# The reciprocal standard deviations of the first half: stored straight from their columns instead of turned and copied, and used three steps later

## The chip, the cores and the metric

One core of a Trainium2 chip (trn2). The metric is the device time in microseconds of one execution of the whole kernel; lower is better.

## The reference, cut to what matters

```
# x: (16, 64, 128) -> 1024 tokens of 128 features; 8 experts, 256 hidden; routing weights ctx and indices itok: 64 choices per token
ln(x) = (x - mean) / sqrt(var + 1e-5)                      # over the 128 features
h     = relu(ln(x) @ proj_in[e].T)          for every expert e
o[e]  = h @ proj_out[e].T
gate[e] = sum over the choices k of ctx[k] * (itok[k] == e)
x = x + sum over e of gate[e] * o[e]
x = x + (silu(ln(x) @ wg.T) * (ln(x) @ wu.T)) @ wd.T       # 384 hidden, int weights / 127
```

## The kernel before, in words

The 1024 tokens lie as columns (128 features on the partitions, tokens along the free dimension) and are worked on in two halves of 512. Each half goes through the eight experts, so there are 16 steps `n` (0 to 7 are the first half, 8 to 15 the second). A step has two hidden blocks of 128, so there are 32 blocks `m`. Every fp32 product is three TensorE products of rounded numbers: high part by high part (L877), the weights' low part by the high part (L878), and the high part of the weights by the low part of the data (L881). `hid` is the first product, `outp` the second; second products run three blocks behind the first ones (`LAG`). After the 16 steps the feed-forward part runs in four quarters of 256 tokens.

Around the matmuls:

- ScalarE takes relu and the high part of each hidden block (`hh`, L525) and copies gates (`gbc`, L519).
- VectorE makes the low part (`hl`, L697), the routing masks (L690) and the product of an expert's output with its gate (`gated`, L708, two buffers).
- GpSimd adds `gated` to `acc` once per step (`accumulate`, L385), computes the low parts of the weights (for the feed-forward weights `lo_ffn`, L364, three blocks), and raises the variances to the power -1/2 (`reciprocal_root`, L370). In the last two steps GpSimd adds only the right 256 columns and VectorE the left 256 (L719).

The order of the work on each engine is written out by hand, as a list that each engine works off in order, with semaphores between the engines.

The first half enters its experts only centred, not divided by its standard deviation: the products are linear up to the relu and the factor is positive, so the sum can be multiplied by 1/std afterwards. That needs 1/std of the 512 tokens of the first half twice. For the second layer norm it is wanted as a column per token (`rescale_turned`, L616, which reads `rstd` straight). For the residual it is wanted along the free dimension, the same on all partitions, and this is the path of the change: `reciprocal_root(1)` puts it into `rstd[:, 0:4]` (token on the partition, four tiles of 128 tokens in four columns); TensorE turns it (`turn_rstd`, L830) into a 4 x 128 corner of the PSUM bank `tr_ps`; ScalarE copies that to `rows` (`copy_rows`, L513); SyncE's queue stores `rows` to `rstd_dram` (L309), waits for it, and loads it back onto all 128 partitions as `rstd_bc` (L311); GpSimd multiplies (`rescale_sum`, L389) and adds x (`add_x`, L393) into `scaled`. `scaled` is read only near the end, when GpSimd adds it to the first two quarters of the result (`add_rest`, L403).

GpSimd's list around the change, before: step 9: accumulate, rescale_sum, reciprocal_root(2); step 10: accumulate, add_x; steps 11, 12, 13: lo_ffn, accumulate; step 14: accumulate of the right columns; step 15: the same, after VectorE's last `gated`.

Who waits for GpSimd's sums: `gated` of step n overwrites the buffer that step n-2 read (L706); VectorE's addition of the left columns in step 14 waits for GpSimd's sum of step 13; TensorE's turn of the last two tiles of the first quarter pair (`turn_y(LN2 + 2)`, L859 into `gate_ps`) waits for GpSimd's sum of step 15 (`acc_done`, 15).

Of the kernel before, what the change touches and what calls it, by code (L numbers as in the profile page):

```python
# [5 lines left out]
def xattn_ffn_program(  # L6
# [31 lines left out]
    ALU = mybir.AluOpType  # L38
    ACT = mybir.ActivationFunctionType

    P = 128
    E = w_experts.shape[1]
# [5 lines left out]
    TPH = N // P  # L48
# [30 lines left out]
    with ExitStack() as ctx:  # L79
        def sb(name, shape, dt=f32):  # L80
            return ctx.enter_context(nc.sbuf_tensor(name, shape, dt))
# [4 lines left out]
        def sem(name):  # L86
            return ctx.enter_context(nc.semaphore(name))
# [4 lines left out]
        acc = sb("acc", [P, T])  # L92
# [5 lines left out]
        ident = sb("ident", [P, P])  # L98
# [9 lines left out]
        rstd = sb("rstd", [P, 2 * TILES])  # L108
# [11 lines left out]
        chl = sb("chl", [P, T], f32r)  # L120
        named = sb("named", [P, N])
        scaled = sb("scaled", [P, N])
        rows = sb("rows", [TPH, P])
        rstd_bc = sb("rstd_bc", [P, N])
        y_tok = sb("y_tok", [P, TPH, P])
        rstd_dram = nc.dram_tensor("rstd_dram", [TPH, P], f32, kind="Internal").ap()
# [15 lines left out]
        tr_ps = bank("tr_ps")  # L142
# [6 lines left out]
        ids_in = [sem(f"ids_in{h}") for h in range(HALVES)]  # L149
        we_in = [sem(f"we_in{e}") for e in range(E)]  # L150
        wf_in = sem("wf_in")
        rstd_turned = sem("rstd_turned")
        rows_ready = sem("rows_ready")
        rows_out = sem("rows_out")
        rstd_in = sem("rstd_in")
        zero_ready = sem("zero_ready")
        zeroed = sem("zeroed")
# [15 lines left out]
        nl_ready = sem("nl_ready")  # L173
# [40 lines left out]
        def half(t, h):  # L214
            return t[:, h * N:(h + 1) * N]
# [55 lines left out]
        @block.sync  # L271
        def _(sp):
            def load_weights_of_choices(h):
                sp.dma_start(half(cw, h), half(ctx_kt, h)).then_inc(cw_in[h], 16)

            def load_choices(h):
                sp.dma_start(half(ids, h), half(ids_kt, h)).then_inc(ids_in[h], 16)

            def load_expert(e):
                sp.dma_start(we[:, e, :], w_experts[:, e, :]).then_inc(we_in[e], 16)  # L280

            def load_part(e, i):
                c = slice(i * CH * P, (i + 1) * CH * P)
                sp.dma_start(we[:, e, c], w_experts[:, e, c]).then_inc(we_part_in[e][i], 16)

            def load_tokens(h):
                c = slice(h * TPH, (h + 1) * TPH)
                sp.dma_start(xt[:, c, :], x_tok[:, c, :]).then_inc(xt_in[h], 16)

            for q in range(2):  # L290
                sp.dma_start(quarter(xf, q), quarter(x_feat, q)).then_inc(xf_in[q], 16)
            load_part(0, 1)
            load_part(1, 1)
            load_weights_of_choices(0)
            load_expert(2)
            load_expert(3)
            load_choices(0)
            load_tokens(1)
            load_expert(4)
            load_tokens(0)  # L300
            for e in range(5, E):
                load_expert(e)
            load_weights_of_choices(1)
            load_choices(1)
            sp.dma_start(wf[:, :], w_ffn).then_inc(wf_in, 16)
            sp.dma_start(half(xf, 1), half(x_feat, 1)).then_inc(xf_in[2], 16)

            sp.wait_ge(rows_ready, 1)
            sp.dma_start(rstd_dram[:, :], rows[:, :]).then_inc(rows_out, 16)  # L309
            sp.wait_ge(rows_out, 16)  # L310
            sp.dma_start(rstd_bc[:, :], rstd_dram.rearrange("t p -> (t p)").partition_broadcast(P)).then_inc(rstd_in, 16)  # L311
            for q in range(QUARTERS):
                if q < QUARTERS - 2:
                    sp.wait_ge(res_ready, q + 1)
                else:
                    sp.wait_ge(res_last, q - QUARTERS + 3)
                sp.dma_start(quarter(out_feat, q), quarter(res, q)).then_inc(stored, 16)
            sp.wait_ge(stored, 16 * QUARTERS)

        @block.gpsimd  # L320
        def _(pool):
# [38 lines left out]
            def lo_ffn(b):  # L360
                pool.wait_ge(w_float, b + 1)
                pool.wait_ge(w_hi, E - 2 + b + 1)
                c = ffn_block(b)
                nc.gpsimd.tensor_tensor(wfl[:, c], wff[:, c], wfh[:, c].bitcast(f32),  # L364
                                        ALU.subtract).then_inc(w_lo, 1)
# [59 lines left out]
            for n in range(1, STEPS - 1):  # L425
                if n + 4 < E:
                    lo_expert(n + 4)
                if n == 1:
                    reciprocal_root(0)
                if E + 3 <= n < E + 6:  # L430
                    lo_ffn(n - E - 3)

                accumulate(n, slice(0, N) if n < STEPS - 2 else slice(Q, N))
                if n == E + 1:
                    rescale_sum()
                if n == E + 2:
                    add_x()
                if n == ROUTING_AT:
                    lo_routing(1)
                if n == ROUTING_AT + 1:  # L440
                    reciprocal_root(1)
                    mask_in_two(MASK_BY_POOL)
                if n == E + 1:
                    reciprocal_root(LN2)
# [12 lines left out]
        def _(act):  # L457
# [50 lines left out]
                act.wait_ge(centred, q + 1)  # L508
                nc.scalar.activation(quarter(nh, q), centred_bank(q)[:, 0:Q], ACT.Copy).then_inc(nh_ready, 1)

            def copy_rows():
                act.wait_ge(rstd_turned, 1)
                nc.scalar.activation(rows[:, :], tr_ps[0:TPH, 0:P], ACT.Copy).then_inc(rows_ready, 1)  # L513

            def gate_copy(n):
                act.wait_ge(gate_done, n + 1)
                if n >= 2:
# [36 lines left out]
            for m in range(M):  # L554
                n = m // CH

                if m == 15:
                    hi_norm(0)
                if m == 31:
                    hi_norm(LN2)  # L560
                hi_hidden(m)
                if m == 2 * E + 3:
                    copy_rows()
                if m == CH * E - 1:
                    show_choices(1)
                if 10 <= m < 10 + TPH:
                    normalise(0, m - 10)
                if 26 <= m < 26 + TPH:
                    normalise(LN2, m - 26)
                if m == 5:  # L570
                    gate_copy(0)
                if m in HI_AT:
                    hi_expert(2 + HI_AT.index(m))
                if m % CH:
                    if E - 1 <= n < E + 2:
                        float_ffn(n + 1 - E)
                else:
                    if n >= 3:
                        gate_copy(n - 2)
                    if n == ROUTING_AT:  # L580
                        hi_routing(1)
                    if E <= n < E + 3:
                        hi_ffn(n - E)
# [25 lines left out]
        def _(dve):  # L609
# [98 lines left out]
                nc.vector.tensor_tensor(dst, step_sum(n, c), gbc[:, n % 2, c],  # L708
                                        ALU.mult).then_inc(gated_ready, 1)

            def rescale_sum():
                dve.wait_ge(acc_done, E - 1)
                dve.wait_ge(rstd_spread, 1)
                nc.vector.tensor_tensor(scaled[:, :], tr_ps[:, :], half(acc, 0), ALU.mult).then_inc(sum_rescaled, 1)

            def accumulate(n, c):

                a = half(acc, n // E)[:, c]
# [89 lines left out]
        def _(pe):  # L808
# [14 lines left out]
                nc.tensor.matmul(centred_bank(q)[:, 0:Q], centre[:, :], quarter(xf, q),  # L823
                                 start=True, stop=True).then_inc(centred, 1)

            def turn_rstd():

                pe.wait_ge(rstd_ready, 2)
                pe.wait_ge(nl_ready, 3)
                nc.tensor.transpose(tr_ps[0:TPH, 0:P], rstd[:, 0:TPH], ident[:, :]).then_inc(rstd_turned, 1)  # L830

            def turn_norm(g):
                if g == 0:
                    pe.wait_ge(ident_ready, 1)
# [9 lines left out]
            def turn_y(g):  # L844

                if g in OTHER_BANK:
                    pe.wait_ge(gbc_ready, STEPS)
                else:
                    pe.wait_ge(nl_ready, 2 + turned_before(g))
                if g == LN2:  # L850
                    pe.wait_ge(acc_done, E - 1)
                    pe.wait_ge(rows_ready, 1)
                else:
                    pe.wait_ge(acc_last, CH)
                    if g > LN2 + 1:
                        pe.wait_ge(acc_done, STEPS - 1)
                for i in GROUPS[g]:
                    c = (i - TILES) * P
                    last = nc.tensor.transpose(turned_tile(g, i), acc[:, c:c + P], ident[:, :])  # L859
                last.then_inc(y_turned, 1)  # L860
# [136 lines left out]
            for m in range(CH, M + LAG - CH):  # L997
                if m == 15:
                    turn_norm(0)
                if m == 2 * E + 3:  # L1000
                    turn_rstd()
                if m == 22:
                    turn_y(LN2)
                if m == 31:
                    turn_norm(LN2)
                if m == 4 * CH:

                    second_product(m - LAG)
                if m < M:
                    first_product(m)  # L1010
                if m == 5:
                    gate(0)
                if m % CH == 0 and m > LAG + 1:
                    gate(m // CH - 2)
                if m >= LAG and m != 4 * CH:
                    second_product(m - LAG)
# [70 lines left out]
```

## Time and profile before

| | |
|---|---|
| median of 3 runs | 75.0 us (74.61 to 75.19) |
| the profiled execution | 75.02 us, of which the span of instructions is 73.2 us and 1.8 us lie around it |
| TensorE (PE) | 69.3 us busy, 95% of the span; granted clock full in every slice |
| VectorE (DVE) | 60.9 us, 83% |
| ScalarE (ACT) | 50.1 us, 68% |
| GpSimd (POOL) | 52.7 us, 72% |
| DMA | 5.65 MB; almost all of it in the first 17 us |

The times of the rows are in microseconds from the start of the span. TensorE's matmuls overlap in the records (each is shown for about 0.39 us and the next starts 0.23 us after it), so its rate is read from one start to the next. PEld is TensorE's weight load, which runs ahead of its matmul. Neighbouring instructions of VectorE, ScalarE and GpSimd also overlap a little.

### The profile page before, as it was taken

How to read it: one execution, taken by the hardware profiler on the slowest of the kernel's cores; microseconds unless marked ns; L12 is line 12 of the kernel's file. 1: busy time of each engine (PE TensorE's matmuls, PEld its weight loads, DVE VectorE, ACT ScalarE, POOL GpSimd, SP SyncE). 2: the span in 40 equal slices, each digit the busy share in tenths (PEclk: the TensorE clock that was granted, in tenths of full speed). 3: DMA queues.
4: the chain of work that ended last, by engine and by line, in shares of the span. 5: the costliest groups of instructions: out<-in, count | busy, mean ns of one | idle time of the engine just before them, and what ended most of it. 6: DMA issues, size and time to landing. Idle time of an engine off the chain costs nothing.

```text
span 73.2 us, 1258 instructions
## 1 busy us (share of the span) xinstructions
PE 69.3 (95%) x360; PEld 58.1 (79%) x360; DVE 60.9 (83%) x141; ACT 50.1 (68%) x108; POOL 52.7 (72%) x60
## 2 busy tenths in 40 slices
PE   2999999999999999999999999999999999999950
PEld 2789866888877887877888888888889998999940
DVE  0025799999999999999987999999998899876570
ACT  1726959892999866898875465697863465987700
POOL 5364787391999949899984393899999477785900
PEclk9999999999999999999999999999999999999999
DMA  0898999981000000000021000000000000000224
GB/s 3 275 301 216 250 374 401 411 331 53 0 0 0 0 13 0 4 0 0 1 93 50 0 0 0 0 0 13 0 0 0 0 0 0 0 9 0 72 72 143
DMA packets 3614, 5.65 MB, mean 77 GB/s; under 512 B 404, under 2 KB 1688, under 8 KB 3608
## 3 DMA queue, kind: packets, MB, share of 16 engines
q1 hardware_dynamic: 3320, 5.31, 21.5%
q10 hardware_dynamic: 288, 0.26, 1.1%
q8 instruction: 3, 0.05, 0.3%
q14 instruction: 3, 0.02, 0.1%
HBM read 5.05 MB, written 0.53 MB: 76 GB/s over the span
## 4 chain that ended last, share of the span: by engine, by line
PE 95%; POOL 1%; DVE 1%; issue 0%; POOLq 0%
PE hid L877 13%; PE hid L881 12%; PE hid L878 12%; PE outp L881 12%; PE outp L877 12%; PE outp L878 12%; PE gate_ps L873 5%; PE outp L814 4%; PE tr_ps L841 2%; PE tr_ps L823 1%; PE gate_ps L823 1%; PE chl_ps L878 1%; PE chl_ps L877 1%; PE chl_ps L881 1%; PE tr_ps L859 1%; PE hid L888 1%
## 5 line engine op out<-in xcount | busy, mean ns | idle before, releaser
L525 ACT ACTIVATE hh<-hid 128x512 fp32r<-128x512 f32 x31 | 18.3, 598 | 7.3 <-PE hid L881 6.9
L697 DVE SCALAR_TENSOR_TENSOR hl<-hid,hh 128x512 fp32r<-128x512 f32 x31 | 20.9, 683 | 1.4 <-ACT hh L525 1.3
L385 POOL TENSOR_TENSOR acc<-acc,gated 128x512 f32<-128x512 f32 (+1 forms) x14 | 17.3, 1232 | 4.7 <-DVE gated L708 4.5
L881 PE MATMUL outp<-hl,weh 128*128 128x512 f32 (+1 forms) x32 | 12.4, 389 | 0.0
L877 PE MATMUL outp<-hh,weh 128*128 128x512 f32 (+1 forms) x32 | 12.3, 384 | 0.0
L878 PE MATMUL outp<-hh,wel 128*128 128x512 f32 (+1 forms) x32 | 12.3, 383 | 0.0
L877 PE MATMUL hid<-nh,weh 128*128 128x512 f32 x29 | 12.0, 415 | 0.0
L881 PE MATMUL hid<-nl,weh 128*128 128x512 f32 x29 | 11.5, 395 | 0.0
L878 PE MATMUL hid<-nh,wel 128*128 128x512 f32 x29 | 11.4, 392 | 0.0
L519 ACT ACTIVATE gbc<-gate_ps 128x512 f32<-128x512 f32 x16 | 9.5, 594 | 1.0 <-PE gate_ps L873 1.0
L690 DVE SCALAR_TENSOR_TENSOR msk<-ids,chl_ps 128x512 fp32r<-128x512 int32 x15 | 10.1, 678 | 0.0
L708 DVE TENSOR_TENSOR gated<-outp,gbc 128x512 f32<-128x512 f32 (+1 forms) x15 | 10.0, 665 | 0.0
L337 POOL TENSOR_TENSOR wel<-we,weh 128x512 fp32r<-128x512 f32 x5 | 6.5, 1297 | 2.0 <-ACT weh L460 1.9
L881 PEld LDWEIGHTS outp<-hl,weh 128*128 128x128 f32 x32 | 6.0, 188 | 1.5 <-DVE hl L697 0.3
L877 PEld LDWEIGHTS outp<-hh,weh 128*128 128x128 f32 x32 | 6.0, 188 | 1.4 <-issue 0.2
L370 POOL TENSOR_TENSOR rstd<-veps,neg_half 128x4 f32<-128x4 f32 (+1 forms) x5 | 4.5, 898 | 3.6 <-DVE veps L638 3.4
L878 PEld LDWEIGHTS outp<-hh,wel 128*128 128x128 f32 x32 | 6.0, 188 | 1.3
L877 PEld LDWEIGHTS hid<-nh,weh 128*128 128x128 f32 x29 | 5.4, 188 | 1.9 <-DVE hl L697 0.5
L397 POOL TENSOR_TENSOR fl<-prod,fh 128x256 fp32r<-128x256 f32 x8 | 5.8, 739 | 1.3 <-ACT fh L536 1.3
L881 PEld LDWEIGHTS hid<-nl,weh 128*128 128x128 f32 x29 | 5.4, 188 | 1.4 <-DVE nl L667 0.2
L873 PE MATMUL gate_ps<-msk,ones 128*128 128x512 f32 x16 | 6.4, 397 | 0.1
L878 PEld LDWEIGHTS hid<-nh,wel 128*128 128x128 f32 x29 | 5.5, 188 | 0.8
(122 smaller groups left out, 156.1 us busy)
## 6 DMA issues: line engine op xcount, KB each, us to landing
we<-w_experts SPq DMA_DIRECT2D x6, 256.0 KB, 7.6
wf<-w_ffn SPq DMA_DIRECT2D x1, 576.0 KB, 8.2
cw<-ctx_kt SPq DMA_DIRECT2D x2, 256.0 KB, 6.0
ids<-ids_kt SPq DMA_DIRECT2D x2, 256.0 KB, 7.4
xt<-x_tok SPq DMA_DIRECT2D x2, 256.0 KB, 7.7
out_feat<-res SPq DMA_DIRECT2D x4, 128.0 KB, 1.7
we<-w_experts ACTq DMA_DIRECT2D x2, 128.0 KB, 3.0
xf<-x_feat SPq DMA_DIRECT2D x2, 128.0 KB, 2.8
```

The costliest lines, as they stand in the source:

```text
L337: nc.gpsimd.tensor_tensor(wel[:, e, :], we[:, e, :], weh[:, e, :].bitcast(f32), ALU.subtract).then_inc(w_lo, 2)
L385: nc.gpsimd.tensor_tensor(a, before, gated[:, n % 2, c], ALU.add).then_inc(acc_done, 1)
L397: nc.gpsimd.tensor_tensor(fl[:, k, :], prod[:, k % PR, :], fh[:, k, :].bitcast(f32), ALU.subtract).then_inc(fl_pool_ready, 1)
L519: nc.scalar.activation(gbc[:, n % 2, :], gate_ps[:, :], ACT.Copy).then_inc(gbc_ready, 1)
L525: nc.scalar.activation(hh[:, m % HR, :], hid_bank(m)[:, :], ACT.Relu).then_inc(hh_ready, 1)
L690: nc.vector.scalar_tensor_tensor(out=msk[:, n % MR, :], in0=half(ids, h), scalar=float(n % E), in1=chl_ps[:, :], op0=ALU.is_equal, op1=ALU ...
L697: nc.vector.scalar_tensor_tensor(out=hl[:, m % HR, :], in0=hid_bank(m)[:, :], scalar=0.0, in1=hh[:, m % HR, :].bitcast(f32), op0=ALU.max, ...
L708: nc.vector.tensor_tensor(dst, step_sum(n, c), gbc[:, n % 2, c], ALU.mult).then_inc(gated_ready, 1)
L873: nc.tensor.matmul(gate_ps[:, :], ones[:, :], msk[:, n % MR, :], start=True, stop=True).then_inc(gate_done, 1)
L877: nc.tensor.matmul(dst, wh, xh, start=start, stop=False)
L878: nc.tensor.matmul(dst, wl, xh, start=False, stop=False)
L881: return nc.tensor.matmul(dst, wh, xl, start=False, stop=stop)
```

## The change

TensorE's turn and ScalarE's copy are dropped, with `rows`, their two semaphores and TensorE's wait for `rows_ready` ahead of its turn of the first sums. SyncE's queue waits for `rstd` itself and stores its four columns in token order: 512 elements of 4 bytes, each to an address of its own next to its neighbour partition's. The load back is unchanged. On GpSimd `rescale_sum` moves from behind the sum of step 9 to behind that of step 12, `add_x` from step 10 to step 13, and each `lo_ffn` one step ahead (10, 11, 12 instead of 11, 12, 13). VectorE's `rescale_sum`, which nothing called, is deleted.

```
             sp.dma_start(half(xf, 1), half(x_feat, 1)).then_inc(xf_in[2], 16)

-            sp.wait_ge(rows_ready, 1)
-            sp.dma_start(rstd_dram[:, :], rows[:, :]).then_inc(rows_out, 16)
-            sp.wait_ge(rows_out, 16)
+            sp.wait_ge(rstd_ready, 2)
+            sp.dma_start(rstd_dram.rearrange("t p -> p t"), rstd[:, 0:TPH],
+                         allow_slow_non_contiguous=True).then_inc(rstd_out, 16)
+            sp.wait_ge(rstd_out, 16)
             sp.dma_start(rstd_bc[:, :], rstd_dram.rearrange("t p -> (t p)").partition_broadcast(P)).then_inc(rstd_in, 16)
...
-                if E + 3 <= n < E + 6:
-                    lo_ffn(n - E - 3)
+                if E + 2 <= n < E + 5:
+                    lo_ffn(n - E - 2)

                 accumulate(n, slice(0, N) if n < STEPS - 2 else slice(Q, N))
-                if n == E + 1:
+                if n == E + 4:
                     rescale_sum()
-                if n == E + 2:
+                if n == E + 5:
                     add_x()
...
-            def copy_rows():
-                act.wait_ge(rstd_turned, 1)
-                nc.scalar.activation(rows[:, :], tr_ps[0:TPH, 0:P], ACT.Copy).then_inc(rows_ready, 1)
...
-                if m == 2 * E + 3:
-                    copy_rows()
...
-            def turn_rstd():
-
-                pe.wait_ge(rstd_ready, 2)
-                pe.wait_ge(nl_ready, 3)
-                nc.tensor.transpose(tr_ps[0:TPH, 0:P], rstd[:, 0:TPH], ident[:, :]).then_inc(rstd_turned, 1)
...
                 if g == LN2:
                     pe.wait_ge(acc_done, E - 1)
-                    pe.wait_ge(rows_ready, 1)
...
-                if m == 2 * E + 3:
-                    turn_rstd()
```

## Rows read from the trace of the kernel before

**Rows 1.** The page, part 4: the chain that ended last, by engine.
```profile
PE 95%; POOL 1%; DVE 1%; issue 0%; POOLq 0%
```

**Rows 2.** Waits from 30 to 60 us: who waited, total us, times, longest us.
```profile
ACT hh L525 <- PE hid L881: 4.6, 8, 1.2
...
PEld hid L877 <- DVE hl L697: 0.3, 1, 0.3
```

**Rows 3.** Timeline of PE around the turn: start, duration, instruction.
```profile
33.07 0.39 PE L878 MATMUL outp<-hh,wel 128*128 128x512 f32 x1
33.30 0.40 PE L881 MATMUL outp<-hl,weh 128*128 128x512 f32 x1
33.54 0.28 PE L830 MATMUL tr_ps<-ident,rstd 128*4 128x128 f32 x1
...
33.89 0.39 PE L878 MATMUL hid<-nh,wel 128*128 128x512 f32 x1
```

**Rows 4.** Timeline of ACT: the copy.
```profile
35.05 0.25 ACT L513 ACTIVATE rows<-tr_ps 4x128 f32<-4x128 f32 x1
```

**Rows 5.** Timeline of POOL; in brackets the idle time ahead and who ended it.
```profile
31.24 1.03 POOL L370 TENSOR_TENSOR rstd<-veps,neg_half 128x4 f32<-128x4 f32 x1
...
41.40 1.29 POOL L385 TENSOR_TENSOR acc<-acc,gated 128x512 f32<-128x512 f32 x1 [2.09 <-DVE gated L708]
42.65 1.30 POOL L389 TENSOR_TENSOR scaled<-rstd_bc,acc 128x512 f32<-128x512 f32 x1
45.22 1.04 POOL L370 TENSOR_TENSOR rstd<-veps,neg_half 128x4 f32<-128x4 f32 x1 [1.27 <-DVE veps L638]
46.47 1.29 POOL L385 TENSOR_TENSOR acc<-acc,gated 128x512 f32<-128x512 f32 x1 [0.22 <-DVE gated L708]
47.73 1.29 POOL L393 TENSOR_TENSOR scaled<-scaled,xf 128x512 f32<-128x512 f32 x1
48.98 1.02 POOL L364 TENSOR_TENSOR wfl<-wff,wfh 128x384 fp32r<-128x384 f32 x1
49.96 1.29 POOL L385 TENSOR_TENSOR acc<-acc,gated 128x512 f32<-128x512 f32 x1
...
54.42 2.35 POOL L385 TENSOR_TENSOR acc<-acc,gated 128x512 f32<-128x512 f32 x2
57.51 0.73 POOL L385 TENSOR_TENSOR acc<-acc,gated 128x256 f32<-128x256 f32 x1 [0.74 <-DVE gated L708]
```

**Rows 6.** Timeline of POOL from 55.8 us: the right columns of step 14.
```profile
55.80 0.98 POOL L385 TENSOR_TENSOR acc<-acc,gated 128x256 f32<-128x256 f32 x1
```

**Rows 7.** Timeline of DVE at the end of the experts and beyond.
```profile
54.87 0.69 DVE L708 TENSOR_TENSOR gated<-outp,gbc 128x512 f32<-128x512 f32 x1
55.75 0.43 DVE L719 TENSOR_TENSOR acc<-acc,gated 128x256 f32<-128x256 f32 x1 [0.19 <-POOL acc L385]
...
57.02 0.42 DVE L708 TENSOR_TENSOR gated<-hid,gbc 128x256 f32<-128x256 f32 x1
...
59.63 0.48 DVE L630 BATCH_NORM_STATS2 stats<-gate_ps 128x6 f32<-128x128 f32 x2
```

**Rows 8.** Timeline of PEld: the turn that waits for GpSimd's last sum.
```profile
58.61 0.25 PEld L859 LDWEIGHTS gate_ps<-ident,acc 128*128 128x128 f32 x2
```

**Rows 9.** The chain in order of time from 57 us: two pairs of turns.
```profile
61.24 0.41 PE tr_ps L841 x2
...
62.45 0.22 PE gate_ps L841 x2
```

**Rows 10.** Timeline of SP: the store and the load back are issued.
```profile
35.32 0.33 SPq L309 DMA_DIRECT2D rstd_dram<-rows  x1
36.51 0.34 SPq L311 DMA_DIRECT2D rstd_bc<-rstd_dram  x1
```

**Rows 11.** DMA issues: KB each, median us from issue to landing.
```profile
rstd_bc<-rstd_dram SPq DMA_DIRECT2D x1, 256.0 KB, 3.1
```

**Rows 12.** The page, part 3: packets, MB, share of 16 engines.
```profile
q1 hardware_dynamic: 3320, 5.31, 21.5%
```

More of the change, by code:

```diff
@@ L122, in xattn_ffn_program @@
         scaled = sb("scaled", [P, N])
-        rows = sb("rows", [TPH, P])
         rstd_bc = sb("rstd_bc", [P, N])
@@ L151, in xattn_ffn_program @@
         wf_in = sem("wf_in")
-        rstd_turned = sem("rstd_turned")
-        rows_ready = sem("rows_ready")
-        rows_out = sem("rows_out")
+        rstd_out = sem("rstd_out")
         rstd_in = sem("rstd_in")
@@ L709, in apply_gate @@
                                         ALU.mult).then_inc(gated_ready, 1)
[L711 to L714, printed above, removed]
             def accumulate(n, c):
```

## The prediction

> **What bounds the kernel now.** I read four views in this order. The chain that ended last says which engine sets the end: TensorE holds 95% of it [rows 1], so only TensorE's own work, or something that makes TensorE wait, can move the time. The waits of the middle of the span then say what TensorE waits for there: once, 0.3 us, for VectorE, and that ahead of the turn in question; everywhere else the others wait for TensorE, ScalarE's relu alone 4.6 us [rows 2]. Work that TensorE loses in this stretch is therefore a gain that the engines behind it can follow. The timelines of TensorE, GpSimd and SyncE around the changed instructions give the prices and the slack. Last, the chain behind 57 us shows the one place after the experts where TensorE stands: a pair of turns takes 0.41 us there and 0.22 us at its next occurrence [rows 9], so 0.19 us is a wait for VectorE.
>
> **Part by part. The turn.** From the matmul ahead of the turn to the second one after it 33.89 - 33.30 = 0.59 us pass; undisturbed, one start follows another after 33.30 - 33.07 = 0.23 us, so two steps are 0.46 us. The turn costs 0.59 - 0.46 = 0.13 us, all of it on TensorE's path [rows 3]. From below its price is zero, if a stall took its place. I take 0.12 us, rounded down because the records round to 0.01 and the neighbours vary by that much. The wait for `rstd` that goes with it never held anything: `rstd` was done at 31.24 + 1.03 = 32.27, the turn ran at 33.54 [rows 3, 5]. The wait for `rows_ready` ahead of TensorE's turn of the sums at 38 us was met at 35.30 [rows 4]. Both removed waits are worth nothing.
>
> **The copy.** 0.25 us of ScalarE [rows 4]. ScalarE waits for TensorE 4.6 us between 30 and 60 us [rows 2], so shorter ScalarE work only lengthens its waits: nothing. The deleted VectorE function was never called: nothing.
>
> **The store.** SyncE's queue now waits for `rstd` (32.27) instead of `rows` (35.30). Behind this wait there stand only the load back and the stores of the result, which wait for the end of the kernel. The old store took 36.51 - 35.32 = 1.19 us from its issue to that of the load which waits for it; the load took 3.1 us [rows 10, 11]. The trace shows no store of single elements. I bound it by packets: the mean packet of the main queue took 0.215 x 16 x 73.2 us / 3320 = 0.076 us of one engine [rows 12], and most of those are far larger than 4 bytes. 512 elements on 16 engines are 32 x 0.076 = 2.4 us; on four engines 9.7 us; all on one 38.9 us. With the round trip of 1.19 us and the load's 3.1 us `rstd_bc` lands at 39.0, 46.3 or 75.5 us. I take the first, since the source has 128 partitions, as the load back has and spread well; the second is as harmless, as the next part shows.
>
> The Trainium skill, "DMA: Bandwidth & Descriptors", section "Rules for kernel authors", speaks against this store: a strided last dimension lowers to one descriptor per element and should be rearranged. By that rule the store alone is slower than the one of 4 rows; no row of this trace can show it. The section "Why a DMA increments its semaphore by 16 and not by 1" says that the slowest dimension of both patterns sets the number of engines, which would be 16 here.
>
> **The order on GpSimd.** Four kinds of work move: rescale_sum and add_x (1.26 us each from start to start: 47.73 - 46.47) go later, the three lo_ffn (0.98 us each: 49.96 - 48.98) go one step ahead [rows 5]. What lo_ffn reads is converted on ScalarE in steps 7 to 10, ahead of the new places of lo_ffn as of the old ones. What matters is that rescale_sum filled a stretch in which GpSimd had nothing to do (idle 2.09 us ahead of the sum of step 9 and 1.27 us behind rescale_sum), and now goes into a stretch without a gap. So I lay out the new list from the start of `reciprocal_root(2)` at 45.22, which VectorE sets [rows 5]: next start 46.22 (0.04 before its end, as elsewhere), lo_ffn to 47.20, sum 10 to 48.46, lo_ffn to 49.44, sum 11 to 50.70, lo_ffn to 51.68, sum 12 to 52.94, rescale_sum to 54.20, sum 13 to 55.46, add_x to 56.72. Sum 13 starts at 54.20 where it started at 54.42. The right columns of step 14 follow at 56.72 instead of 55.80 [rows 6] and end at 57.45 with the 0.73 us that such a sum takes alone; the right columns of step 15 wait for that sum's end (0.09 us, as 54.42 + 1.29 = 55.71 to 55.80 shows [rows 5, 6]) and run from 57.54 to 58.27. Before they ran from 57.51 to 58.24 [rows 5]. The 1.26 us are taken by three gaps: 0.22 us ahead of sum 10, 0.09 us ahead of step 14, and 0.74 us ahead of step 15, with the 0.25 us by which step 14 was longer than 0.73. GpSimd ends the experts 0.03 us later, with everything used up.
>
> Who would notice: TensorE's turn at 58.61 waits for this last sum [rows 8]; it had 58.61 - 58.24 = 0.37 us to spare. With TensorE 0.12 us ahead it comes at 58.49, and the start of GpSimd's list, which hangs on VectorE and through it on TensorE, is 0.12 us ahead too: the sum ends at 58.15 and 0.34 us are left. Sum 12 ends at 51.68 + 1.29 = 52.97, ahead of the `gated` of step 14 at 54.87 that overwrites its buffer [rows 7]; the steps before have at least as much. VectorE's left sum of step 14 waited 0.19 us for sum 13 [rows 7]; this wait goes, and what is late next is VectorE's own `gated`, and after it TensorE, which doesn't wait for it: no gain at the end.
>
> **One price in that list is open.** The sum of step 14 took 0.98 us where the equal one of step 15 took 0.73 [rows 5, 6]. The long one ran beside VectorE's sum of the left columns at 55.75, the short one began after VectorE's last `gated` had ended [rows 7]. So a GpSimd instruction beside such a VectorE sum is 0.25 us longer. After the change add_x (55.46 to 56.72) lies beside both of VectorE's left sums, so it may take 0.25 to 0.50 us more; from below, nothing more. The last sum then ends at 58.15, 58.40 or 58.65, and with 0.09 us for the signal TensorE, ready at 58.49, stands 0, 0 or 0.25 us.
>
> The Trainium skill, "GPSIMD Engine Reference", section "1. Specifications", has the rule for this: GpSimd shares its SBUF interfaces with VectorE and contends with instructions of it that have two SBUF inputs. The trace agrees: `acc<-acc,gated` is such an instruction. By the rule add_x is hit twice.
>
> That stall would not last. VectorE reads the turned tiles only at 59.63 [rows 7], half a microsecond after they are there, so they may be late by 0.25 us without moving VectorE; and TensorE's wait of 0.19 us at 61.24 is for VectorE [rows 9], so TensorE gets 0.19 of 0.25 us back there. The net loss is at most 0.06 us. I take the middle case, no stall.
>
> **Sum.** 75.02 - 0.12 = 74.90 us for the profiled execution, which is 0.02 us from the median of 75.0; between 74.89 and 75.02 over the bounds of this paragraph. I predict 74.9 us. All of that is 0.2%; a change below 1% is about what a measurement of this kernel cannot tell from no change.
>
> **Rivals.** (A) The turn is free: TensorE finds a stall in its place, at 33.8 us for `hl` or at 58.5 us for the last sum. For it speaks the 0.3 us wait for `hl` two microseconds earlier [rows 2]; against it that no wait follows between there and 60 us. Time 75.0 to 75.1. (B) GpSimd is late throughout: its list has no gap left between 45.2 and 58.3 us, so each further prolongation reaches the last sum at once. From 0.34 us on TensorE stands; if three or four of the ten instructions take 0.25 us more, TensorE loses 0.4 to 0.7 us and gets 0.19 back: 75.02 - 0.12 + 0.2 to 0.5 = 75.1 to 75.4. Against it: all sums of 512 columns took 1.29 us, whatever ran beside them. (C), slower: the element store is served by one engine. It decides from the point where `rstd_bc` lands behind 52.9 us, that is, where the store takes over 52.9 - 32.3 - 3.1 = 17.5 us. At 38.9 us it lands at 75.5, GpSimd stands 22.6 us in rescale_sum, and behind it wait sum 13, VectorE and TensorE: about 97 us. Against it: the load back with its 128 partitions takes 3.1 us for 256 KB, where its 128 packets on one engine would be 128 x 0.076 = 9.7 us. A store of 17.5 to 20 us would give 75 to 77.5. (D) A larger gain: the wait of 0.19 us at 61.24 and VectorE's 0.19 us go too, 74.6; nothing in the list shortens VectorE's chain to that turn, so it is unlikely. (E) The store doesn't do what it says, for instance the compiler routes it in another way: no effect on time below the 17.5 us, as above.
>
> **How the numbers follow.** Forecast (74.85 to 75.0) 0.62; A 0.15; B 0.10; C 0.06; D 0.05 and 0.02 for a larger gain that I can't name. The likeliest case gives 74.9. The range takes in A, B and D and the scatter of the three runs (74.61 to 75.19) around them: 74.5 to 75.4; C stays out. Faster by over 1% (under 74.25): 0.03. Slower by over 1% (over 75.75): C and the tail of B, 0.07. Within 1%: 0.90.
>
> **What would show each step.** The two matmuls around 33.5 us 0.23 us apart with nothing between; TensorE's later starts 0.12 us ahead of the old ones up to 58 us. The store issued at about 32.3, the load 2 to 4 us later. On GpSimd no gap from 45.1 to 57.5, step 15's sum at about 57.4, add_x longer than 1.29 us if the contention is real. TensorE's weight load at 58.5 with or without a wait on L385. The prediction is wrong if GpSimd stands in rescale_sum at 52.8, if sums of 512 columns take more than 1.3 us, or if the wait at 61.1 grows.

## The result and the profile after

| | before | changed |
|---|---|---|
| median | 75.1 us (74.61 to 75.42, 6 runs) | 76.05 us (75.5 to 76.17, 6 runs) |
| ratio to before, 95% interval | | 1.0142, 1.0104 to 1.0179 |
| profiled execution (its span) | 75.02 us (73.2) | 76.16 us (74.3) |

The change made the kernel 1.4% slower by the ratio, about 1 us (the medians lie 0.95 us apart). The forecast was 74.9 us with a range of 74.5 to 75.4: wrong in sign and outside the range, on the side that had been given 7 chances in 100 (slower by over 1%) and by a mechanism that was not among the rivals.

The chain that ended last, by engine (page, part 4). TensorE held 95% of it before [rows 1]:

```profile
PE 83%; DVE 10%; issue 1%; ACT 1%; POOL 1%; ACTq 0%; DVEq 0%; POOLq 0%
```

VectorE now holds a tenth of the chain. The waits from 30 to 64 us, against [rows 2], which end at 60 us (who waited, for whom, total us, times, longest us):

```profile
ACT xn L491 <- DVE shift L636: 1.5, 1, 1.5
PEld hid L857 <- DVE hl L689: 1.2, 2, 0.9
...
PE hid L857 <- DVE hl L689: 0.4, 1, 0.4
PEld tr_ps L839 <- issue: 0.3, 1, 0.3
PEld gate_ps L839 <- issue: 0.2, 1, 0.2
```

TensorE has a new wait for VectorE's `hl`. (PE's 0.4 us is short because matmuls overlap; PEld's 0.9 us is the same stop.) Two lines of the timeline of VectorE say where it comes from:

```profile
46.41 0.97 DVE L636 SCALAR_TENSOR_TENSOR shift<-mv,rstd 128x4 f32<-128x4 f32 x1
...
56.46 1.18 DVE L706 TENSOR_TENSOR acc<-acc,gated 128x256 f32<-128x256 f32 x1
```

The same `shift` in the kernel before:

```profile
46.29 0.16 DVE L644 SCALAR_TENSOR_TENSOR shift<-mv,rstd 128x4 f32<-128x4 f32 x1
```

`shift` works on 4 columns and took 0.16 us there; the left sum took 0.43 [rows 7]. Both are shown as running, not as waiting: the list of waits names `shift` and `hl`, but nothing in it points to GpSimd. GpSimd's timeline does, against [rows 5]:

```profile
45.33 1.04 POOL L368 TENSOR_TENSOR rstd<-veps,neg_half 128x4 f32<-128x4 f32 x1 [2.53 <-DVE veps L630]
46.34 1.02 POOL L362 TENSOR_TENSOR wfl<-wff,wfh 128x384 fp32r<-128x384 f32 x1
...
53.56 1.30 POOL L387 TENSOR_TENSOR scaled<-rstd_bc,acc 128x512 f32<-128x512 f32 x1
54.81 1.30 POOL L383 TENSOR_TENSOR acc<-acc,gated 128x512 f32<-128x512 f32 x1
56.08 1.28 POOL L391 TENSOR_TENSOR scaled<-scaled,xf 128x512 f32<-128x512 f32 x1
57.33 0.92 POOL L383 TENSOR_TENSOR acc<-acc,gated 128x256 f32<-128x256 f32 x1
58.94 0.74 POOL L383 TENSOR_TENSOR acc<-acc,gated 128x256 f32<-128x256 f32 x1 [0.69 <-DVE gated L700]
```

The lo_ffn that was moved one step ahead starts at 46.34 and ends at 47.36; `shift` comes at 46.41 and ends at 47.38. add_x starts at 56.08 and ends at 57.36; the left sum comes at 56.46 and ends at 57.64. Each time VectorE's instruction ends only after GpSimd's has ended, by 0.02 and 0.28 us. VectorE works in order, so `hl` behind `shift` is 0.8 us late, and TensorE stands for it:

```profile
47.20 0.39 PE L861 MATMUL outp<-hl,weh 128*128 128x512 f32 x1
48.03 0.50 PE L857 MATMUL hid<-nh,weh 128*128 128x512 f32 x1 [0.45 <-DVE hl L689]
```

TensorE's starts, instruction by instruction, lie behind those of before by a distance that changes at few places:

| place (time of before) | changed minus before, us | what happened |
|---|---|---|
| up to 33.3 | +0.16 | arises in the first 12 us; what has gathered by 31 us differs from run to run: -0.5 to +0.5 in later profiles |
| 33.89 | +0.04 | the turn is gone: -0.12 |
| 38.35 | +0.13 | TensorE stands at its turn of the first sums: +0.09, or +0.11 from just ahead of it |
| 46.2 | +0.08 | -0.05, no single place |
| 47.59 | +0.78 | behind `shift`: +0.70 |
| 58.35 | +0.92 | the turn behind the left sums: +0.12, from +0.80 just ahead of it |
| 58.85 | +1.14 | the turn behind GpSimd's last sum: +0.22 |
| end of the matmuls | +1.10 | |

The store and the load back, on SyncE's queue, against [rows 10, 11], and the landing times (KB, us from issue):

```profile
32.46 0.39 SPq L306 DMA_DIRECT2D rstd_dram<-rstd  x1
41.05 0.34 SPq L309 DMA_DIRECT2D rstd_bc<-rstd_dram  x1
```

```profile
rstd_bc<-rstd_dram SPq DMA_DIRECT2D x1, 256.0 KB, 5.0
rstd_dram<-rstd SPq DMA_DIRECT2D x1, 2.0 KB, 8.6
```

From issue to landing the store takes 8.6 us and the load 5.0; the data are there at 46.05, and GpSimd asks for them at 53.56.

### The profile page after: what moved, and what is told of

Read it like the earlier page. It is cut to its first block, busy times and chain, and to the rows that moved or that the text cites. A ratio compares the mean times of both kernels' runs of the same rounds, so it can differ in the third digit from the quotient of the medians.

```text
span 74.3 us, 1254 instructions
## 1 busy us (share of the span) xinstructions
PE 69.9 (94%) x359; PEld 57.9 (78%) x359; DVE 62.0 (83%) x141; ACT 49.8 (67%) x107; POOL 52.6 (71%) x60
## 4 chain that ended last, share of the span: by engine, by line
PE 83%; DVE 10%; issue 1%; ACT 1%; POOL 1%; ACTq 0%; DVEq 0%; POOLq 0%
PE hid L857 11%; PE hid L861 11%; PE hid L858 11%; PE outp L861 10%; PE outp L857 10%; PE outp L858 10%; PE gate_ps L853 4%; PE outp L801 4%; DVE hl L689 2%; DVE gated L700 2%; PE tr_ps L822 2%; DVE y_tok L608 1%; DVE stats L622 1%; DVE shift L636 1%; PE tr_ps L839 1%
```

## The experiments

The theory that I tested: **a VectorE instruction that reads two operands from SBUF cannot run while a GpSimd instruction runs that reads SBUF; whichever comes second waits, or both are stretched.** Its rivals: the slow store holds things up (theory 2), or GpSimd's list is simply late (theory 3). Ratios are to runs of the kernel before on the same chip, with 95% intervals.

In one execution the first 31 us alone move the end by up to 0.5 us. So each run is also given by what TensorE loses against the kernel before from 34 us on, behind the place of the removed turn, and by what of it arises at the matmul behind `shift` (47.4 us) and at the two turns (57.8 and 58.7 us). In the changed kernel that is 1.06 us, of which 0.70 at `shift` and 0.34 at the turns.

**The order alone (e1_order_only).** Kernel before, with only these lines changed:

```
-                if E + 3 <= n < E + 6:
-                    lo_ffn(n - E - 3)
+                if E + 2 <= n < E + 5:
+                    lo_ffn(n - E - 2)
...
-                if n == E + 1:
+                if n == E + 4:
                     rescale_sum()
-                if n == E + 2:
+                if n == E + 5:
                     add_x()
```

> The kernel before with GpSimd's new order alone; turn, copy and the old store stay. Theory 1 (a VectorE instruction with two SBUF inputs stands until the GpSimd instruction beside it ends): the order alone costs what the change cost plus the 0.12 us that the turn gives back, so 76.2 to 76.3 us against 75.1; shift (128x4) takes 0.9 to 1.0 us beside lo_ffn instead of 0.16, the first left sum over 1 us beside add_x. Theory 2 (the store of single elements, 8.6 us from issue to landing, holds up the engines): 75.1, shift 0.16. Theory 3 (GpSimd's list is late, my rival B): slower, but with the sums late and shift short.

Measured: 1.0115 (1.0039 to 1.0192). VectorE's timeline shows the two long instructions with the old store in place:

```profile
46.02 0.97 DVE L644 SCALAR_TENSOR_TENSOR shift<-mv,rstd 128x4 f32<-128x4 f32 x1
...
56.07 1.18 DVE L719 TENSOR_TENSOR acc<-acc,gated 128x256 f32<-128x256 f32 x1
```

TensorE loses 1.01 us from 34 us on, 0.69 at `shift` and 0.34 at the turns, as with the whole change. The order alone brings the loss; theory 2 falls. Whether it costs 0.12 us more than the whole change, as expected, is below what this run resolves.

**lo_ffn back (e2_lo_back).** Changed kernel with `if E + 3 <= n < E + 6: lo_ffn(n - E - 3)`.

> The changed kernel with the three lo_ffn back in steps 11 to 13; rescale_sum and add_x stay in steps 12 and 13. GpSimd then stands idle for a moment between reciprocal_root(2) and the sum of step 10, and shift runs in it. Theory 1: shift back to under 0.3 us, TensorE's stall of 0.7 us at 48 us gone, the collision with add_x stays: 75.3 to 75.4. Theory 2: 76.1 as the changed kernel. Theory 3: GpSimd ends no earlier, so 76.1.

Measured: 1.015 (1.0067 to 1.0234): a miss in time. `shift` is short again, and another part of the same mechanism took the gain. VectorE, then GpSimd:

```profile
46.74 0.16 DVE L636 SCALAR_TENSOR_TENSOR shift<-mv,rstd 128x4 f32<-128x4 f32 x1
...
56.63 1.50 DVE L706 TENSOR_TENSOR acc<-acc,gated 128x256 f32<-128x256 f32 x1 [0.65 <-POOL acc L383]
```

```profile
55.31 1.29 POOL L383 TENSOR_TENSOR acc<-acc,gated 128x512 f32<-128x512 f32 x1
56.56 1.29 POOL L391 TENSOR_TENSOR scaled<-scaled,xf 128x512 f32<-128x512 f32 x1
```

With rescale_sum still in step 12, sum 13 ends only at 56.60; VectorE waits 0.65 us for it, and add_x, started 0.07 us ahead of VectorE's left sum, holds that sum until 58.13. A list of waits shows 0.65 us; VectorE loses 1.7. TensorE loses nothing at `shift` and 1.20 us at the turns. I had looked at the one collision and left the other to stay as it was. By its time alone this run would have fitted theories 2 and 3; against them speaks that the loss at `shift` is gone.

**Without add_x (e3_no_add_x)**, and **both at once (e8_lo_back_no_add_x)**. Changed kernel, and e2, each without:

```
-                if n == E + 5:
-                    add_x()
```

> The changed kernel without add_x, so x is missing from the residual of the first two quarters. Theory 1: the left sum of step 14 takes 0.43 to 0.7 us instead of 1.18; TensorE's two late turns at 58.7 and 59.8 come 0.1 and 0.3 us earlier; shift stays at 0.97: 75.7 to 75.8. Theory 2: 76.1. Theory 3 (GpSimd's list too full): taking 1.26 us out of it would give back nearly all, 75.0.

> Both at once: the three lo_ffn back in steps 11 to 13 and no add_x (x missing from the residual of the first two quarters); store of single elements, no turn. Theory 1: nothing left but the gain of the turn: 74.9 to 75.0 against 75.1. Theory 2: 76.0, since the store is still there.

Measured: 1.0108 (1.0069 to 1.0147) and 0.9961 (0.9921 to 1.0). Both leave x out of the residual of the first two quarters. In e3 the left sum takes 0.42 us and `shift` still 0.97; TensorE loses 0.68 us at `shift` and nothing at the turns. By the ratios e3 can't be told from the changed kernel, as their intervals overlap; these places tell them apart. In e8 the two instructions take 0.43 and 0.16 us, and the loss is gone while the store of single elements is still there and the turn still removed.

e8 also shows what a late sum costs without a collision, since it differs from e2 in add_x alone:

```profile
56.06 0.43 DVE L704 TENSOR_TENSOR acc<-acc,gated 128x256 f32<-128x256 f32 x1 [0.64 <-POOL acc L383]
```

VectorE waits as long for sum 13 as in e2 (0.64 and 0.65 us), but its sum then takes 0.43 us instead of 1.50, and TensorE loses 0.13 us at the turns instead of 1.20. So the 1.4% lie with `shift` behind lo_ffn and the left sum behind add_x. Theory 3 doesn't hold for e3, which takes 1.26 us off GpSimd's list and keeps the whole loss at `shift`.

**The collision by itself (e6a_spare_tt, e6b_spare_memset, e10_spare_one_input).** Kernel before, with one spare GpSimd instruction behind reciprocal_root(2), where GpSimd had been idle:

```
                 if n == E + 1:
                     reciprocal_root(LN2)
+                    nc.gpsimd.tensor_tensor(spare[:, :], xf[:, 0:3 * P], xf[:, 0:3 * P], ALU.subtract)   # e6a
+                    nc.gpsimd.memset(spare[:, :], 0.0)                                                  # e6b, 1024 columns
+                    nc.gpsimd.tensor_scalar(spare[:, :], ids[:, 0:3 * P], 1.0, None, ALU.is_equal)       # e10
```

> The kernel before, with a spare GpSimd instruction of two inputs (128x384, about 1.0 us, its result unused) behind reciprocal_root(2), where GpSimd stood idle. Nothing else is moved. Theory 1: shift takes 0.9 to 1.0 us, TensorE stands 0.7 us at 48 us, 75.6 to 75.7 against 74.9. If shift stays at 0.16, theory 1 is wrong and the time stays at 74.9.

> The same place, but the spare GpSimd instruction is a memset of 128x1024 (about 1.0 us), which reads nothing. Theory 1a (any GpSimd instruction holds VectorE's two-input instruction up): shift 0.9 to 1.0 us, 75.6. Theory 1b (only GpSimd's reads do): shift 0.16, 74.9 to 75.0.

> The kernel before with a spare GpSimd instruction that reads one input (128x384, int32, compared with a constant, about 1.1 us) behind reciprocal_root(2). Theory 1e (any read of GpSimd holds VectorE up): shift 0.9 to 1.1 us, 75.5. Theory 1f (only two-input instructions of GpSimd do, or the memset's result holds for all but those): shift 0.16, about 75.1 as with the memset.

Measured: 1.0086 (1.0049 to 1.0124), 1.0047 (1.0008 to 1.0086) and 1.0068 (1.0025 to 1.0111). For each, the spare instruction in GpSimd's timeline and `shift` in VectorE's. e6a:

```profile
45.62 0.83 POOL L446 TENSOR_TENSOR spare<-xf 128x384 f32<-128x384 f32 x1
```

```profile
45.68 0.79 DVE L646 SCALAR_TENSOR_TENSOR shift<-mv,rstd 128x4 f32<-128x4 f32 x1
```

e6b:

```profile
45.84 0.95 POOL L446 MEMSET spare<- 128x1024 f32 x1
```

```profile
45.91 0.16 DVE L646 SCALAR_TENSOR_TENSOR shift<-mv,rstd 128x4 f32<-128x4 f32 x1
```

e10:

```profile
46.39 1.19 POOL L446 TENSOR_SCALAR spare<-ids 128x384 f32<-128x384 int32 x1
```

```profile
46.44 0.47 DVE L646 SCALAR_TENSOR_TENSOR shift<-mv,rstd 128x4 f32<-128x4 f32 x1
```

The intervals of the three times overlap, so the times alone decide nothing here; the durations of `shift` and TensorE's starts do. Two inputs on GpSimd hold `shift` up to the end (45.62 + 0.83 = 46.45; shift ends at 46.47), and TensorE loses 0.50 us at `shift` and nothing at the turns. A memset of about the same length (0.95 us), in the same place, doesn't touch `shift`: GpSimd's being busy is not enough. That its reading is what counts is the reading of these three runs; none separates the reading from other differences between the instructions. One input holds it for part of the time only, between my two alternatives; why 0.31 us and not the whole stays open. The times of e6b and e10 are above what `shift` explains: the spare microsecond also makes sum 13 late, VectorE waits 0.88 and 0.94 us for it ahead of the left sum, and TensorE loses 0.36 and 0.44 us at the two turns. That is rival B, at that price for about one microsecond more in a list with hardly a gap.

**Another form of shift (e9_shift_one_input).** Changed kernel, with

```
-                nc.vector.scalar_tensor_tensor(out=shift[:, r], in0=mv[:, r, 0], scalar=-1.0, in1=rstd[:, r],
-                                               op0=ALU.mult, op1=ALU.mult).then_inc(shift_ready, 1)
+                for i in GROUPS[g]:
+                    last = nc.vector.tensor_scalar(shift[:, i:i + 1], mv[:, i, 0:1], rstd[:, i:i + 1], -1.0,
+                                                   ALU.mult, ALU.mult)
+                last.then_inc(shift_ready, 1)
```

> The changed kernel, but shift is made by four VectorE instructions of one column each (mean column, with 1/std as a scalar operand per partition) instead of one with two data inputs. Theory 1c (only two data inputs from SBUF collide with GpSimd): each of the four takes under 0.2 us beside lo_ffn, TensorE's stall at 48 us shrinks to 0.2, 75.4 to 75.6. Theory 1d (also such an instruction stands, as a variance instruction with one input took 0.44 to 0.61 us beside GpSimd): the first takes 0.8 to 0.97 and the time stays at 76.

Measured: 1.0108 (1.0075 to 1.0141).

```profile
46.20 0.58 DVE L637 TENSOR_SCALAR shift<-mv,rstd 128x1 f32<-128x1 f32 x4
```

```profile
46.13 1.02 POOL L362 TENSOR_TENSOR wfl<-wff,wfh 128x384 fp32r<-128x384 f32 x1
```

Four instructions of 0.15 us each, all done 0.37 us before lo_ffn ends: they don't wait for it. TensorE's weight load now waits 0.5 us instead of 0.9, and TensorE loses 0.29 us at `shift` instead of 0.70; that it is not less goes with the four instructions, which take 0.58 us together where the one took 0.16 unhindered. The ratio's interval overlaps with that of the change, and the ratio is above what theory 1c forecast (75.4 to 75.6 against 75.1, so at most 1.007): the durations bear theory 1c out, the time doesn't.

**The change without the move (e7_old_order).** Changed kernel with GpSimd's old list.

> The change without the move: store of single elements, no turn and copy, GpSimd's list as before. rescale_sum is then due at 42.7 us and the load back lands at about 46. Expected from the changed kernel's times: GpSimd stands from 42.8 to 46 or later, reciprocal_root(2) comes 2 us late, and with it shift, for which VectorE and so TensorE stand: 76.5 to 77.5. If it stays at 75, the move wasn't needed.

Measured: 1.0751 (1.0683 to 1.0818), 80.6 us: slower than expected by 3 us and more. GpSimd and TensorE, and then the windows of the core (us, busy time of PE, PEld, DVE, ACT, POOL, granted clock, DMA share, GB/s):

```profile
47.13 1.27 POOL L387 TENSOR_TENSOR scaled<-rstd_bc,acc 128x512 f32<-128x512 f32 x1 [4.54 <-DMA rstd_bc<-rstd_dram]
```

```profile
51.30 0.80 PE L857 MATMUL hid<-nh,weh 128*128 128x512 f32 x1 [3.88 <-DVE hl L689]
```

```profile
50.00:54.00 4.00, 2.70 (x6) 2.15 (x7) 4.00 (x7) 2.86 (x7) 3.65 (x4) 0.50 0.02 4
54.00:58.00 4.00, 4.00 (x14) 3.19 (x13) 2.71 (x5) 1.89 (x4) 3.70 (x4) 0.72 0.01 2
```

So the store of single elements does need its long cover: rescale_sum in its old place waits 4.5 us, TensorE, busy until then, stands 3.9 us, and behind that stop its granted clock is 0.50 from 50 to 54 us (1.2 instead of 2.4 GHz), which the expectation had left out. In the profiled execution TensorE loses another 2.4 us while it works at the lower clock, from 51.3 to 56.4 us. That execution is the longest of the four, 81.4 us at a mean granted clock of 0.957; the others took 80.0 to 80.7 us at 0.977 and 0.978, so their clock cost less.

**Two versions without the collision (e4_add_x_tail, e5_packed_store).** e4 is the changed kernel with another list; e5 keeps the old list and stores the four columns as they lie, in runs of 16 bytes:

```
# e4: lo_ffn in steps 11 to 13, and
+                if n == E + 2:
+                    rescale_sum()
...
             for k in BY_POOL[1:]:
                 lo_prod(k)
+                if k == 1:
+                    add_x()
# e5
+            sp.dma_start(rstd_dram[:, :], rstd[:, 0:TPH]).then_inc(rstd_out, 16)          # rstd_dram is (128, 4)
...
+            sp.dma_start(rstd_bc[:, :], rstd_dram.rearrange("p t -> (p t)").partition_broadcast(P)).then_inc(rstd_in, 16)
...
+                nc.gpsimd.tensor_tensor(scaled[:, :].rearrange("q (t p) -> q t p", t=TPH),
+                                        rstd_bc[:, :].rearrange("q (p t) -> q t p", t=TPH),
+                                        half(acc, 0).rearrange("q (t p) -> q t p", t=TPH), ALU.mult).then_inc(sum_rescaled, 1)
```

> The changed kernel with the turn gone and the store of single elements kept, but another list for GpSimd, laid out so that no long GpSimd instruction is under way when VectorE comes to shift or to the left sums: rescale_sum behind the sum of step 10, lo_ffn in steps 11 to 13, add_x behind the second low part of the feed-forward (about 62 us, where GpSimd stood 0.7 us). Theory 1: shift 0.16, left sums 0.43, 0.1 us under the kernel before: 74.8 to 74.9 against 74.9. Theory 3 (the list is full and late): 75.5 or more.

> GpSimd's list as in the kernel before, no turn, no copy; the four columns are stored as they lie (128 runs of 16 bytes, token within tile first) and loaded back in that order, and rescale_sum reads them with a stride of 16 bytes. Theory 1: if the store lands within 5 us of its issue, rescale_sum starts at 42.6 as before and the time is 74.8 against 74.9; if it takes 8.6 us like the store of single elements, GpSimd stands until 46 us, reciprocal_root(2), shift and the normalised tiles come 2 us late, and it is 76 or more. A strided read that is slower than 1.30 us shows in rescale_sum alone.

Measured: 0.9985 (0.9951 to 1.002) and 0.9995 (0.9964 to 1.0026). Both take back all of the loss, with `shift` at 0.17 and 0.16 us and the left sums at 0.43; neither can be told from the kernel before. The packed store (issue of the store and of the load, then GpSimd's use):

```profile
32.06 0.33 SPq L306 DMA_DIRECT2D rstd_dram<-rstd  x1
33.48 0.33 SPq L308 DMA_DIRECT2D rstd_bc<-rstd_dram  x1
```

```profile
42.36 1.56 POOL L386 TENSOR_TENSOR scaled<-rstd_bc,acc 128x512 f32<-128x512 f32 x1
```

It lands in 1.4 us, so nothing on GpSimd has to move; the strided read costs rescale_sum 0.26 us in a stretch in which GpSimd is idle. And yet the 0.12 us of the turn don't reach the end. PEld at the turn of the first sums in e5, and GpSimd's sums of steps 6 and 7 ahead of it:

```profile
37.65 0.42 PEld L840 LDWEIGHTS tr_ps<-ident,acc 128*128 128x128 f32 x4 [0.33 <-issue]
```

```profile
34.86 2.67 POOL L382 TENSOR_TENSOR acc<-acc,gated 128x512 f32<-128x512 f32 x2
```

This turn waits for the sum of step 7 (`acc_done`, 7), which ends at 34.86 + 2.67 = 37.53. TensorE's starts in e5 are 0.29 us earlier than in the kernel before just ahead of the removed turn, 0.38 behind it, and 0.32 at the turn of the sums: of the 0.09 us that the removed turn gives here, 0.07 are given back four microseconds later. The changed kernel shows the same (+0.16, +0.04, +0.13).

**One more step (e12_packed_fl_later).** e5, with `lo_prod(0)` behind `reciprocal_root(3)`:

> The kernel with the packed store and the old list, and on GpSimd the first low part of the feed-forward moved behind reciprocal_root(3), so that no GpSimd instruction is under way when VectorE makes the variances of the first two tiles (0.44 us there, 0.17 elsewhere). Theory 1: that instruction takes 0.17, reciprocal_root(3) starts 0.2 to 0.3 us earlier, TensorE's wait of 0.19 us at 61 us goes: 0.2 us under the packed store alone, 74.5 against 74.8. Rival: VectorE's own order holds the turn up, nothing changes, 74.7.

Measured: 1.0023 (0.9992 to 1.0054): no gain, as the rival had said, but not by its mechanism. The two variance instructions of VectorE:

```profile
58.55 0.17 DVE L632 TENSOR_SCALAR veps<-mv 128x2 f32<-128x2 f32 x1
...
59.70 0.55 DVE L632 TENSOR_SCALAR veps<-mv 128x2 f32<-128x2 f32 x1
```

The first is short now, and the `reciprocal_root` behind it starts at 58.80 instead of 59.12; the second, a microsecond later, runs into the low part that was moved (59.48 to 60.22) and takes 0.55 instead of 0.17. The collision was moved, not removed, and TensorE waits for VectorE at 61 us as before (its weight load 0.28 us, in e5 0.2).

## Why the prediction was wrong, point by point

**The turn: right in size, wrong in where it goes.** 0.12 us are gone at 33.9 us as worked out. The step "no wait follows between there and 60 us", taken against rival A, failed: no wait showed because TensorE came just late enough to its turn of the first sums. GpSimd and PEld before:

```profile
35.11 2.68 POOL L385 TENSOR_TENSOR acc<-acc,gated 128x512 f32<-128x512 f32 x2
```

```profile
37.85 0.50 PEld L859 LDWEIGHTS tr_ps<-ident,acc 128*128 128x128 f32 x4
```

The sum of step 7 ended 35.11 + 2.68 = 37.79, and that turn's weight load started at 37.85: 0.06 us of slack, which a list of waits cannot show. Its semaphore had to be looked up in the code and its last supplier in GpSimd's timeline, since the profile puts the stop down to "issue". It gave back 0.09 us.

**The copy and the removed waits: right** in that none of them shows in the time; the wait for `rows_ready` was met early, while the wait for the sum of step 7 beside it had only the 0.06 us to spare.

**The store: wrong in size, right in effect.** Forecast: 1.2 + 2.4 us, landing of `rstd_bc` at 39.0. Measured: 8.6 us, landing at 46.05, nearly the figure of the four-engine bound (46.3) but for another reason. A window of the trace of the changed kernel from 33 to 34 us:

```profile
DMA packets 528, 0.00 MB, mean 2 GB/s; under 512 B 528, under 2 KB 528, under 8 KB 528
## 3 DMA queue, kind: packets, MB, share of 16 engines
q1 hardware_dynamic: 528, 0.00, 25.2%
```

All packets are out in under 0.4 us, 0.252 x 16 / 528 = 0.008 us of one engine each, a tenth of the 0.076 that I took; then seven microseconds pass until the load that waits for them is issued at 41.05. The mean packet was the wrong price at both ends: moving is cheaper and completion far dearer. The Trainium skill, "DMA: Bandwidth & Descriptors", section "Anatomy of one DMA — SWDGE (gpsimd) path", which is on transfers that GpSimd issues (this one is issued by SyncE), says that the completion can cause a surprisingly long delay when the target is HBM. The trace agrees in that the time passes behind the last packet, with 8.6 us in all for 512 runs of 4 bytes; but 128 runs of 16 bytes to the same HBM took 1.4, and why the single elements take so much longer stays open. The 17.5 us of rival C were not reached, so the slow store cost nothing here; e7 shows what it costs without cover.

**The order on GpSimd: the step that failed.** The list itself came in the forecast's sequence, from 45.33 on; sum 13 started at 54.81 instead of 54.20, because GpSimd waited for late `gated` of VectorE ahead of sums 11 (0.34 us) and 12 (the `gated` ended at 52.16, the sum started at 52.31), and the last sum was late for the same reason. What failed is "One price in that list is open": I read a GpSimd instruction stretched by VectorE's left sum (0.98 instead of 0.73 [rows 5, 6]) and concluded that add_x would be 0.25 to 0.50 us longer. It took 1.28, no longer at all; VectorE's sum took 1.18 instead of 0.43. I had the collision at the right place and charged the wrong engine. In [rows 6] VectorE's sum had started 0.05 us before GpSimd's; add_x, which doesn't wait for the end of sum 13, starts 0.38 us before VectorE's. And I looked for the collision only where I had seen one, not at `shift`, which reads `mv` and `rstd`, two operands in SBUF. Moving lo_ffn ahead by a step closed GpSimd's pause of 0.22 us in which `shift` had run at 46.29. The forecast counted these "0.22 us ahead of sum 10" among the gaps that take up the moved work; that VectorE used this gap was not asked. So the term for VectorE held up by GpSimd stood at nothing in the sum; it measured 0.70 us of TensorE's time at `shift` and 0.34 at the two turns.

The trace of before had the price. VectorE, and beside it GpSimd, at 20 and at 59 us:

```profile
20.02 0.68 DVE L644 SCALAR_TENSOR_TENSOR shift<-mv,rstd 128x4 f32<-128x4 f32 x1
...
58.95 0.44 DVE L638 TENSOR_SCALAR veps<-mv 128x2 f32<-128x2 f32 x1
```

```profile
19.39 1.29 POOL L385 TENSOR_TENSOR acc<-acc,gated 128x512 f32<-128x512 f32 x1
...
58.63 0.73 POOL L397 TENSOR_TENSOR fl<-prod,fh 128x256 fp32r<-128x256 f32 x1 [0.38 <-ACT fh L536]
```

`shift` took 0.68 us there, until 20.70, and GpSimd's sum ended at 20.68; the variances took 0.44 us, until 59.39, and GpSimd's low part ended at 59.36. The group of the two `shift` has a spread of 0.16 to 0.68 us for equal work. Read that way, the sum would have been: `shift` held from 46.3 to the end of lo_ffn, 0.8 us on VectorE with `hl` right behind it and TensorE waiting for `hl`: +0.7; the left sum held by add_x: +0.3 to 0.5 at the two turns; the turn -0.1. That is 75.9 to 76.1. The trace of before gives the first of these; the amount at the turns is taken from the result.

The rule of the Trainium skill quoted in the forecast ("GPSIMD Engine Reference", "1. Specifications": shared SBUF interfaces, contention with VectorE instructions that have two SBUF inputs or run in a 2-port performance mode) was the right rule, read in one direction. e6a agrees with it; e9 agrees too, since instructions of one column with one data input pass; the variance instructions, with one input, are held (0.44 to 0.62 us for two columns beside GpSimd, 0.17 alone; 0.26 for four columns at 30.90, until 31.16, where GpSimd's sum ended at 31.13), which would fit the rule's second condition, but no run here shows the mode of an instruction.

**The rivals.** A came true for the most part (the turn's gain given back, at 38 us and not at 33.8 or 58.5). B did not bring the loss, though e6b (0.36 us) and e8 (0.13 us) show that it is real once the list is longer. C's threshold was not reached. The missing rival was a VectorE instruction held by GpSimd.

**What the signs said.** The two matmuls at 33.7 lie 0.23 us apart with nothing between: right. TensorE's starts 0.12 us ahead up to 58 us: gained only up to the turn at 38. The store at 32.46: right; the load 2 to 4 us later: wrong, 8.6. No GpSimd gap: nearly (0.34 us ahead of sum 11, made by late VectorE); but step 15's sum came at 58.94 instead of about 57.4, behind a wait of 0.69 us for VectorE. add_x longer than 1.29: wrong, and this was the sign for the misjudged direction.

## What to carry to other kernels

Before work is moved into a pause of GpSimd, look at what VectorE does in that pause: a tiny instruction with two SBUF operands, in front of the work that TensorE waits for, turned 1.02 us of GpSimd into 0.70 us of the kernel here, and neither busy shares nor lists of waits name GpSimd for it. Read the spread (min and max) of equal short instructions in the trace; where it is wide, put the other engine's timeline beside the long one. A wait that never shows may have 0.06 us of slack, so a gain on the bounding engine must be followed through each semaphore it will meet, with the finish time of its supplier.

## What the runs showed of the hardware that was not expected

- `shift` (128x4, two SBUF inputs, 0.16 us alone) took 0.97, 0.79 and 0.47 us beside GpSimd instructions with two, two and one input, and 0.16 beside a memset of 0.95 us. A left sum (0.43 alone) took 1.18 and 1.50 us beside add_x. With VectorE first, GpSimd's sum took 0.98 instead of 0.73.
- A store of 512 single 4-byte elements to HBM had all packets out within 0.4 us and landed after 8.6 to 9.4 us (seven profiles); the same 2 KB in runs of 16 bytes landed after 1.4 us. The load back took 5.0 to 5.4 us behind the former, 4.3 behind the latter and 3.1 in the kernel before. Why is open in both cases.
- In e7, after a stop of 3.9 us behind full activity, TensorE's granted clock was 0.50 from 50 to 54 us and 0.72 on average from 54 to 58, and 1.00 from 58 to 62.
